# Normalising x's rows for the cross-attentions on GpSimd in place of ScalarE, from the third batch on

**Profile.** The page is one execution under the profiler, slowest core; times in us unless marked ns, Lnnn a source line. Parts: engine busy times, 40 slices in busy tenths (PEclk is TensorE's granted clock), DMA queues, the critical chain, the costliest instruction groups (busy, mean ns, idle before and its releaser), DMA issues. The chain is left out here.

```text
span 1333.8 us, 34600 instructions
## 1 busy us (share of the span) xinstructions
PE 1137.5 (85%) x13167; PEld 929.9 (70%) x13167; DVE 1101.4 (83%) x2341; ACT 885.7 (66%) x2039; POOL 367.5 (28%) x358
## 2 busy tenths in 40 slices
PE   2788866898999989999876777767999999999996
PEld 1666753676776767768645666644889989999895
DVE  6788876899999999998745888866888888888884
ACT  1898862586776767767715988732777777777772
POOL 7122201000000000000032222002366666666763
PEclk9999988899999999999988999756999999999999
DMA  7422201334335343353222222008677788888870
GB/s 224 111 74 59 61 23 44 96 80 110 115 79 156 74 108 115 82 152 75 69 75 74 74 59 60 25 0 274 217 237 231 233 241 237 241 239 243 232 204 3
DMA packets 209042, 170.31 MB, mean 128 GB/s; under 512 B 85661, under 2 KB 190274, under 8 KB 208882
## 3 DMA queue, kind: packets, MB, share of 16 engines
q1 hardware_dynamic: 193650, 146.88, 37.0%
q0 software_dynamic: 15232, 21.26, 7.5%
HBM read 126.13 MB, written 42.86 MB: 127 GB/s over the span
## 5 line engine op out<-in xcount | busy, mean ns | idle before, releaser
L1993 POOL DMA_INDIRECT out<-m_yo,m_xg x70 | 162.2, 2317 | 133.4 <-DVE m_yo L2109 118.3
L2015 ACT ACTIVATE m_hf<-m_ps,m_bue 128x256 f32<-128x256 f32 x280 | 117.3, 471 | 106.9 <-PE m_ps L84 106.9
L1181 ACT ACTIVATE f_pr<-f_ps,f_nb 128x256 f32<-128x256 f32 x256 | 108.0, 478 | 72.2 <-DVE f_nb L1464 71.7
L82 PE MATMUL m_ps<-m_ds,m_hs 128*128 128x256 f16 x560 | 152.6, 273 | 0.3 <-DVE m_yo L2109 0.3
L84 PE MATMUL m_ps<-m_ds,m_hs 128*128 128x256 f16 x560 | 152.6, 273 | 0.0
L83 PE MATMUL m_ps<-m_ds,m_hs 128*128 128x256 f16 x560 | 152.6, 273 | 0.0
L83 PE MATMUL m_ps<-m_xt,m_us 128*128 128x256 f16 x560 | 152.6, 273 | 0.0
L82 PE MATMUL m_ps<-m_xt,m_us 128*128 128x256 f16 x560 | 152.6, 273 | 0.0
L84 PE MATMUL m_ps<-m_xt,m_us 128*128 128x256 f16 x560 | 152.6, 273 | 0.0
L723 PE MATMUL x_ps<-ident,x_pr 128*120 128x128 f32 x512 | 82.3, 285 | 40.4 <-DVE x_pt L808 29.8
L1672 DVE SCALAR_TENSOR_TENSOR m_ds<-m_draw,m_ds 128x2048 f16<-128x2048 f32 x35 | 80.2, 2292 | 41.3 <-ACT m_ds L1660 41.3
(11 more groups left out here) (386 smaller groups left out, 3872.2 us busy)
## 6 DMA issues: line engine op xcount, KB each, us to landing
m_uraw<-in_L_ffn_Wup SPq DMA_DIRECT2D x35, 1024.0 KB, 5.4
m_draw<-in_L_ffn_Wdown SPq DMA_DIRECT2D x35, 1024.0 KB, 5.8
head_values<-f_v_row SPq DMA_DIRECT2D x16, 520.0 KB, 5.1
f_vh<-head_values SPq DMA_DIRECT2D x16, 520.0 KB, 3.5
head_outputs<-f_at_row SPq DMA_DIRECT2D x16, 512.0 KB, 2.9
f_at_in_t<-head_outputs SPq DMA_DIRECT2D x16, 512.0 KB, 5.9
x_q_stack<-x_queries SPq DMA_DIRECT2D x48, 128.0 KB, 2.8
x_queries<-x_qt SPq DMA_DIRECT2D x16, 256.0 KB, 2.4
```

The source lines that it names most:

```text
L82: pe.matmul(out, lhs[0], rhs[0], start=(n == 0), stop=False)
L1181: ins = act.activation(pr[h % 2][:, ti, :], S(h)[:, ti, :], ACT.Exp, bias=nb[h % 2][:, ti:ti + 1])
L1993: pool.indirect_dma_start(rows_of, bass.IndirectOffsetOnAxis(xg[j % RING][:, ti, D:D + 1].bitcast(I32), 0), yo[j % 2][:, ti, :], None, bou ...
L2015: ins = act.activation(hf[:, q, m, :], U(q)[:, m, :], ACT.Gelu, bias=weights.bue[par][:, 2 * q + m:2 * q + m + 1], scale=UNSPLIT)
```

**Starting point.**

- median of 3 runs: 1342.09 us (1334.37 to 1343.16)
- the profiled execution: 1335.52 us, span 1333.8 us
- TensorE matmul busy: 1137.5 us, 85% of the span
- VectorE busy: 1101.4 us, 83%
- ScalarE busy: 885.7 us, 66%
- GpSimd busy: 367.5 us, 28%
- ScalarE, normalising rows in the cross-attentions (L584): 32 instructions, median 600 ns

**Reference program.**

```python
x = x + jnp.tanh(g_xattn[0]) * _L0_xattn_ref(_layernorm(x, axis=-1), ctx_1024, ctx_1024, mask_Bx1xS2_bk0, ...)
...
def _L0_xattn_ref(query, key, value, mask, Wq, bq, Wk, bk, Wv, bv, Wo, bo):
    Q = (query @ Wq + bq).reshape(B, Lq, NUM_HEADS, D_K).transpose(0, 2, 1, 3)
    K = (key @ Wk + bk).reshape(B, Lk, NUM_HEADS, D_K).transpose(0, 2, 1, 3)
    V = (value @ Wv + bv).reshape(B, Lk, NUM_HEADS, D_K).transpose(0, 2, 1, 3)
    scores = jnp.einsum('bhqd,bhkd->bhqk', Q, K) / SCALE
    ...
    attn = jax.nn.softmax(scores, axis=-1)
    ...
    out = jnp.einsum('bhqk,bhkd->bhqd', attn, V)
    out = out.transpose(0, 2, 1, 3).reshape(B, Lq, D_MODEL)
    return out @ Wo + bo
```

**Change tried.** GpSimd's list gets the two row tiles of batch b+1 between the limbs of batch b's queries and those of its values, for b = 1 to 6, as `tensor_scalar` with a multiplication and an addition whose operands are a row's rstd and nmr. ScalarE keeps those of batches 0 and 1. GpSimd first waits for nmr, for ScalarE's four tiles, and each time until the buffer's last reader (the transposes of batch b-1's rows) is through. The same semaphore counts the tiles.

```diff
@@ -572,10 +572,22 @@
                 chain(pool.memset(zeros[:], 0.0))
                 chain(pool.memset(zeros[:, D:D + 1].bitcast(I32), TOKENS))
                 assert chain.n == zeros_made
+            def normalised_x(b):
+                pool.wait_ge(*produced((XN_T, b - 2)))
+                for ti in range(TPB):
+                    tile = TPB * b + ti
+                    pool.tensor_scalar(xn[b % 2][:, ti, :], s.x[:, tile, :], s.rstd[:, tile:tile + 1], nmr[:, tile:tile + 1],
+                                       ALU.mult, ALU.add).then_inc(xn_ready, 1)
+
             pool.wait_ge(limbs_made, LIMBS)
+            pool.wait_ge(nmr_ready, 1)
+            pool.wait_ge(xn_ready, 2 * TPB)
             for b in range(1, B):
-                for kind in (K_T, Q_T, V_):
-                    limbs(pool, chain, b, kind)
+                limbs(pool, chain, b, K_T)
+                limbs(pool, chain, b, Q_T)
+                if b + 1 < B:
+                    normalised_x(b + 1)
+                limbs(pool, chain, b, V_)
 
         @block.scalar
         def _(act):
@@ -649,8 +661,6 @@
                     earlier(b, u, XA_LAG - 1, pt_part)
                     if b < B:
                         exps(b, u)
-                    if b + 2 < B and 1 <= u <= TPB:
-                        normalised_x(b + 2, u - 1)
                     for what in tensor_steps(b, u):
                         if what[0] in (CTX_T, XN_T, K_T, Q_T, HO_T):
                             evacuate(what)
```

**Estimate beforehand.** No engine alone was taken to bound the two cross-attention stages. Gains of 3 us in the first and 1.2 us in the second summed to 4 us off the median of 1342, so 1338 us, range 1329 to 1346.

**After the run.** Change in run time: -0.44%.

Over 15 runs each the kernel went from 1342.09 to 1337.37 us (1330.39 to 1340.71). The ratio of the runs is 0.9956, with a 95% interval of 0.994 to 0.9972, which is 5.9 us off, between 3.8 and 8.1. The profiled execution spans 1331.2 us, 2.6 less than before.

The account below looks back on a forecast made before the run.

Parts of the forecast that it names:

- the two stages at some 275 us: The two cross-attention stages, where the change acts on six of eight batches each: some 275 us of 1334.
- 0.98 us a batch is the most that can come back: ScalarE's queue in both cross-attentions: 24 normalisations at 0.49 us each, at most 0.98 us a batch, 11.8 over twelve batches.
- Nothing new lands on the path; the rows are there in time: GpSimd in both cross-attentions: rows ready by 113 us even at twice 1.6 us a batch, transposes taken at 116.91.
- 0.8 was estimated by columns: GpSimd's normalisation: 0.8 us for 256 columns, 1.6 us a batch, from 2972 ns for 960 columns.
- The strongest way to the other side: GpSimd holds VectorE up: GpSimd's SBUF accesses add half of 24 times 0.8 us to VectorE's chain: 10 us, 1348 us; no separate chance.
- First stage: 0.5 us a batch, since ScalarE will wait longer for the transposes of the rows: First cross-attention: part of 0.98 us becomes longer waits for TensorE's transposes (0.19 us at 116.91); gain 3 us in all.
- Second stage: 0.2 us a batch, since ScalarE waits for VectorE's maxima: Second cross-attention: ScalarE already waits 0.30 us for maxima, VectorE has a tenth of its time free; gain 1.2 us.
- VectorE had more room in the first stage: First cross-attention: VectorE busy 16.19 us of 20 against ScalarE's 17.58; in the second they are level, 17.73 and 17.83.

**Why the prediction held, and where its reasons did not.**

It gave 1338 us, within 1%, with a range of 1329 to 1346; the kernel took 1337.37 us (ratio 0.9956). The range also holds 1342, the time of the kernel before, so the number alone says little for the mechanism. A "period" below is the time from GpSimd's cast of one batch's values to that of the next, and a batch is worked through in eight units, 0 to 7. The prediction put the two stages at some 275 us; by their bounds of 30 to 195 and 700 to 860 us they are 325. Its sum doesn't use this figure.

**The main cause.** Two instructions a batch, of 0.49 us each, left ScalarE's list. ScalarE works that list off in order, and before the change it showed no idle time between the copy of the queries at unit 0 and the 0.19 us ahead of unit 5's copy of the transposed rows. In the first cross-attention a period went from 18.21 to 17.78 us, in the second from 18.97 to 18.64, at the same granted clock of 1.00. With the normalisation left out on GpSimd too, the periods were the same 17.78 and 18.64 us: the gain is what ScalarE no longer does, and GpSimd takes nothing of it back. At equal clocks the six periods of the first stage together took 108.76 us before and 106.25 after, 2.5 less; in the second the first period fell by 0.92 (17.44 to 16.52) and five by 0.33. That is 5.1 us, beside 5.9 (3.8 to 8.1) by the ratio.

A run from the other side is weaker evidence. With the copy of the values out of PSUM given to ScalarE in VectorE's place (0.28 us of its queue) the first stage's period rose again, to 18.01 us; but the copy also brought ScalarE a wait of 0.41 us for TensorE, so the rise isn't the work alone.

**"0.98 us a batch is the most that can come back."** It held. ScalarE's busy time in a batch fell by 0.9 and 0.75 us, the period by less, except in the first of the second stage, where all 0.92 us passed through. Why that one differs is open.

**"Nothing new lands on the path; the rows are there in time."** It held, with room. GpSimd took 0.55 us each, where 0.8 was estimated by columns, and finished 0.8 us before the values came. With the normalisation left out altogether the period was the same 17.78 us, and with it done twice also.

**"The strongest way to the other side: GpSimd holds VectorE up."** It didn't happen. The instructions of VectorE that ran beside GpSimd's normalisations took as long as before the change: 0.18 us for the second of the statistics, 0.66 for the maxima and 0.68 for the low halves of the transposed exponentials in the first stage, 0.28 for the maxima of one head in the second. The Trainium skill, in "SBUF — State Buffer", section "Who interferes with whom", has it that a VectorE instruction with at most one SBUF input, outside the 2-port modes, does not contend with GpSimd. The trace agrees: these have at most one input from SBUF, and none took longer.

**"First stage: 0.5 us a batch, since ScalarE will wait longer for the transposes of the rows."** The size was near, 0.43, but the reason failed. The wait named, for the rows' transposes at unit 5, stayed at 0.19 us. The new gaps came earlier, 0.24 us ahead of a copy at unit 3 and 0.43 ahead of the copy of the transposed context. Of the second the profile puts 0.29 us down to TensorE; for the first it names nobody. I read that as a round trip: TensorE's next scores waited 0.61 us for ScalarE's exponentials, and behind those scores come the transposes that ScalarE wants next; with less of its own to do in between, it arrives first. No run cut TensorE's part of that trip alone, so this isn't shown, and what ends these gaps stays open.

**"Second stage: 0.2 us a batch, since ScalarE waits for VectorE's maxima."** This term was too small: 0.33 us in five periods and 0.92 in the first, 2.6 us in all where 1.2 was forecast. That the whole sum came so near (4.2 us forecast, 5.1 by the periods) is in part luck: the first stage gave less than its 3 us, the second more than its 1.2. The reason failed as well: the wait for the maxima stayed at 0.30 to 0.31 us. What grew was, as in the first stage, the time ahead of the copy of the transposed context (from the four exponentials' start 1.57 us, where it was 1.14), and, by 0.18 us, the time ahead of the copy of the transposed rows (1.35 us where it was 1.17).

**VectorE in each stage.** That VectorE had more room in the first stage held: with 0.68 us of its work moved out of the way the period changed by 0.03 us only, though its list looks unbroken from unit 1 to unit 5 after the change. In the second stage the same move brought 0.2 to 0.4 us (18.64 and 18.84 to 18.44 and 18.46), so there VectorE is part of the bound after the change. In the kernel before it brought nothing there (18.97 and 19.03), so it helps only once ScalarE has less to do.

**What the sum left out: the clock.** In the profiled executions one of the second to sixth periods in the second stage had a clock of 0.91 before and three after, at 0.6 to 0.9 us each. And the next stage started 39.5 us after the last values' cast of the first stage, where it was 38.4, with a clock of 0.76 in place of 1.00 from 166 to 180 us. Together these are 2.3 to 2.9 of the 5.1 us, and so the profiled span fell by 2.6 us only. That the change caused the lower clock is not shown: each is one execution, and on average over the executions the granted clock was 0.944 with the change (15) and 0.945 in the kernel before (31, taken with the later runs).

**What to carry to other kernels.**

A price for work taken off an engine is its share of the queue (start to next start), and what passes through is what is left when that engine next has to wait for somebody; here it was 0.43 and 0.33 of 0.98 us in most batches, and nearly all of it in one. Look for the data that the relieved engine will reach too early in the very next units, not for the wait that is longest over the whole batch. An unbroken list of another engine in the timeline doesn't make it the bound: moving some of its work away tells, and here it said no in one stage and yes in the next.

**What was not expected of the hardware.**

- The granted clock moves a period by more than the change does: 17.78 us at 1.00 and 18.79 at 0.91 in the first stage with the same instructions, 21.19 at 0.84 in the second against 19.03. The single profiled spans differ by 2.6 us, where the periods at the same clock add up to 5.1.
- The kernel before with two small instructions of VectorE moved had a period of 18.26 us, as before, and yet showed the lower clock in three periods of five in the first stage and four of five in the second; over its ten executions the clock was 0.940 on average, against 0.945 without the move. Its median was 1345.69 us, at a ratio of 1.002 (0.9995 to 1.0046). Why the clock fell so often there is open.
- GpSimd's tensor_scalar took 554 ns for 256 float32 columns with two operands per row, where 960 columns from bytes on 32 rows, with one, had taken 2972 ns in the kernel before: 2.2 ns a column against 3.1. So the estimate of 0.8 us by columns was too high by 0.25 us.
